# An attention loop with the value product moved to the end of each cycle

## The diff under test

The value product of n - 2 moves from behind the scores to the end of the cycle. The transposed probabilities get four buffers, two for each rank. Transposes of the input, of the router's input, logits and masks move ahead of the projections, and partly to the other bank; the transposed router state moves to the end of the cycle. The factors of rank 0 are computed in their own cycle, those of rank 1 in the next one. ScalarE copies rank 0's transposes after two exponentials and rank 1's after all eight, and moves most small pieces between the ranks. VectorE's and GpSimd's orders follow. The waits of the shared banks are split into `ps_m_free` and `ps_v_free`.

```diff
-        probT = [sb(f"probT{i}", [128, 1024]) for i in range(2)]
+        probT = [sb(f"probT{i}", [128, 1024]) for i in range(4)]
...
 # GpSimd
                 if exists(n - 1):
-                    scaled(n - 1, (p - 1) % PAIRS, 0)
                     scaled(n - 1, (p - 1) % PAIRS, 1)
...
+                scaled(n, p, 0)
...
 # ScalarE
-                for c in range(4):
-                    exp(n, p, 0, c)
-                exp(n, p, 1, 0)
-                exp(n, p, 1, 1)
-                exp(n, p, 1, 2)
+                exp(n, p, 0, 0)
+                exp(n, p, 0, 1)
                 if exists(n - 1):
-                    to_sbuf(n - 1, 0)
...
-                exp(n, p, 1, 3)
+                    to_sbuf(n - 1, (p - 1) % PAIRS, 0)
                 if exists(n + 1):
                     k_evac(n + 1, (p + 1) % PAIRS)
-                if exists(n - 1):
-                    to_sbuf(n - 1, 1)
+                exp(n, p, 0, 2)
+                exp(n, p, 0, 3)
...
                 if q2 is not None and p == 6:
+                    tokens_in(q2)
                     choices_t(q2)
+                if q1 is not None and p == 7:
+                    hidden_tokens(q1)
+                for c in range(4):
+                    exp(n, p, 1, c)
+                if exists(n - 1):
+                    to_sbuf(n - 1, (p - 1) % PAIRS, 1)
...
 # VectorE
+                if exists(n - 3):
+                    masked(n - 3, b if p >= 3 else b - 1)
...
+                maxes(n, p, 0)
                 if exists(n - 1):
-                    factors(n - 1, (p - 1) % PAIRS, b if p >= 1 else b - 1)
...
+                    factors(n - 1, (p - 1) % PAIRS, 1, b if p >= 1 else b - 1)
+                if q2 is not None and p == 7:
+                    masks(q2)
+                maxes(n, p, 1)
...
+                if exists(n + 1):
+                    q_evac(n + 1, (p + 1) % PAIRS, b if p + 1 < PAIRS else b + 1)
...
+                if exists(n + 1):
+                    v_evac(n + 1, (p + 1) % PAIRS)
...
                 if q2 is not None and p == 6:
                     gates(q2)
...
+                factors(n, p, 0, b)
...
 # TensorE
                 scores(n, p)
-                if exists(n - 2):
-                    values(n - 2, (p - 2) % PAIRS, n + 1)
+
+                if exists(n - 3):
+                    pe.wait_ge(s["om_ready"], n - 2)
+                else:
+                    pe.wait_ge(s["v_ready"], n + 1)
+                if q1 is not None and p == 1:
+                    normed_t(q1)
+                if q2 is not None and p == 2:
+                    routed_t(q2)
+                if q2 is not None and p == 3:
+                    router_hidden(q2)
+                if q2 is not None and p == 5:
+                    logits(q2)
                 if q2 is not None and p == 7:
                     masks(q2)
-                    to_keys(n - 1, (p - 1) % PAIRS, 0)
                 if exists(n + 1):
                     ps_m_free(b, p, q2, q1)
...
                     qk_proj((p + 1) % PAIRS)
-                if exists(n - 1) and not (q2 is not None and p == 7):
+                if exists(n - 1):
                     to_keys(n - 1, (p - 1) % PAIRS, 0)
...
+                    ps_v_free(p, q2, q1)
                     v_proj((p + 1) % PAIRS)
                 if exists(n - 1):
                     to_keys(n - 1, (p - 1) % PAIRS, 1)
...
                 if q2 is not None and p == 4:
-                    logits(q2)
+                    router_hidden_t(q2)
                 if q2 is not None and p == 6:
                     choices_t(q2)
                 if q1 is not None and p == 7:
                     hidden_t(q1)
+                if exists(n - 2):
+                    values(n - 2, (p - 2) % PAIRS, n + 2 if exists(n + 1) else n + 1)
...
 # TensorE, the end
-            values(LAST - 1, PAIRS - 2, LAST + 1)
-            pe.wait_ge(s["om_ready"], LAST)
             to_keys(LAST, PAIRS - 1, 0)
             to_keys(LAST, PAIRS - 1, 1)
+            pe.wait_ge(s["om_ready"], LAST - 1)
+            values(LAST - 1, PAIRS - 2, LAST + 1)
+            pe.wait_ge(s["om_ready"], LAST)
             values(LAST, PAIRS - 1, LAST + 1)
```

More of the change, by code:

```diff
@@ L228, in scaled @@
                 u = 2 * (p % 2) + r
-                if r == 0:
-                    pool.wait_ge(s["fac_ready"], n + 1)
+                pool.wait_ge(s["fac_ready"], 2 * n + r + 1)
                 for h in range(2):
@@ L249, in cycle @@
                 n = PAIRS * b + p
+                if q2 is not None and p == 0:
+                    rsqrt(rms, ms, "ms_ready", "rms_ready", q2)
                 if q2 is not None and p == 4:
                     norm_affine(q2)
-                if exists(n - 3):
+                if exists(n - 3) and p != 4:
                     summed(n - 3, (p - 3) % PAIRS, b if p >= 3 else b - 1)
                 if exists(n - 1):
-                    scaled(n - 1, (p - 1) % PAIRS, 0)
                     scaled(n - 1, (p - 1) % PAIRS, 1)
-                if q2 is not None and p == 0:
-                    rsqrt(rms, ms, "ms_ready", "rms_ready", q2)
+                if exists(n - 3) and p == 4:
+                    summed(n - 3, (p - 3) % PAIRS, b)
                 if q1 is not None and p == 0:
@@ L286, in _ @@
             summed(LAST - 2, PAIRS - 3, B - 1)
-            scaled(LAST, PAIRS - 1, 0)
             scaled(LAST, PAIRS - 1, 1)
@@ L305, in normed_t @@
                 act.wait_ge(s["xn_ps"], q + 1)
-                act.activation(x_nT[:, :], ps_m[:, 0:T], ACT.Copy).then_inc(s["xnT_ready"], 1)
+                act.activation(x_nT[:, :], ps_v[:, 0:T], ACT.Copy).then_inc(s["xnT_ready"], 1)
             def forget_input(q):
@@ L333, in router_hidden_t @@
                 act.wait_ge(s["hrT_ps"], q + 1)
-                act.activation(hr_T[:, :], ps_v[:, 0:128], ACT.Relu).then_inc(s["hrT_ready"], 1)
+                act.activation(hr_T[:, :], ps_m[:, 0:128], ACT.Relu).then_inc(s["hrT_ready"], 1)
             def gate_exp(q):
@@ L364, in exp, with to_sbuf @@
                                accum_out=den[:, u * 4 + c:u * 4 + c + 1]).then_inc(s["probs_ready"], 1)
-            def to_sbuf(n, r):
+            def to_sbuf(n, p, r):
                 act.wait_ge(s["pT_ps"], 2 * n + r + 1)
-                act.activation(probT[r][:, :], ps_t[:, :], ACT.Copy).then_inc(s["pT_ready"], 1)
+                act.activation(probT[2 * (p % 2) + r][:, :], ps_t[:, :], ACT.Copy).then_inc(s["pT_ready"], 1)
             def cycle(b, p, q2, q1):
                 n = PAIRS * b + p
-                if q2 is not None and p == 0:
-                    hidden_tokens(q2)
+                if q1 is not None and p == 1:
+                    normed_t(q1)
+                if q2 is not None and p == 2:
+                    routed_t(q2)
                 if q2 is not None and p == 6:
                     gate_exp(q2)
-                if q2 is not None and p == 7:
-                    tokens_in(q2)
-                for c in range(4):
-                    exp(n, p, 0, c)
-                exp(n, p, 1, 0)
-                exp(n, p, 1, 1)
-                exp(n, p, 1, 2)
-                if exists(n - 1):
-                    to_sbuf(n - 1, 0)
[L385 to L388, removed]
-                exp(n, p, 1, 3)
+                exp(n, p, 0, 0)
+                exp(n, p, 0, 1)
+                if exists(n - 1):
+                    to_sbuf(n - 1, (p - 1) % PAIRS, 0)
                 if exists(n + 1):
                     k_evac(n + 1, (p + 1) % PAIRS)
-                if exists(n - 1):
-                    to_sbuf(n - 1, 1)
-                if q1 is not None and p == 0:
-                    normed_t(q1)
+                exp(n, p, 0, 2)
+                exp(n, p, 0, 3)
                 if q1 is not None and p == 1:
@@ L399, in cycle @@
                     output_z(q1)
+                if q2 is not None and p == 4:
+                    router_hidden_t(q2)
                 if q2 is not None and p == 6:
+                    tokens_in(q2)
                     choices_t(q2)
+                if q1 is not None and p == 7:
[4 more added lines that the diff above has]
+                    to_sbuf(n - 1, (p - 1) % PAIRS, 1)
             normed_t(0)
@@ L418, in _ @@
             k_evac(0, 0)
+            hidden_tokens(1)
             for p in range(PAIRS):
@@ L428, in _ @@
             for r in range(2):
-                to_sbuf(LAST, r)
+                to_sbuf(LAST, PAIRS - 1, r)
         @block.vector
@@ L542, in logits @@
                 dve.wait_ge(s["lg_ps"], q + 1)
-                dve.tensor_tensor(tile2(lg[:, :]), tile2(ps_m[:, 0:2 * NE]), over_tiles(rb2_bc[:, :]),
+                dve.tensor_tensor(tile2(lg[:, :]), tile2(ps_v[:, 0:2 * NE]), over_tiles(rb2_bc[:, :]),
                                   ALU.add).then_inc(s["lg_ready"], 1)
@@ L587, in masks @@
                 dve.wait_ge(s["mask_ps"], q + 1)
-                dve.tensor_scalar(seq(mask, q, 2 * T), ps_m[:, :], 1.0, None, ALU.mult).then_inc(s["mask_ready"], 1)
```

(91 more changed lines are left out.)

## The program it belongs to

```python
x = x + rms_norm(o_t * c_t / n_t)               # recurrence over t of the layer-normed input, gates i, f, o, z
h = relu(layernorm(xn @ rW1.T) * ln_g + ln_b)   # router; xn = layernorm(x)
tp, ti = top_k(softmax(h @ rW2.T), 2)
gates = one_hot(ti) * (tp / tp.sum(-1))
for e in range(8):
    q, k, v = (heads(xn @ w[e].T) for w in (qW, kW, vW))        # 16 heads of 8
    p = softmax(q @ k.T / sqrt(8))                              # over all 256 keys
    out += (merge(p @ v) @ oW[e].T) * gates[e]
x = x + out
```

## Baseline

| | |
|---|---|
| median of three runs | 1223.32 us (1222.19 to 1223.37) |
| the profiled execution | 1223.66 us, span 1221.9 us |
| TensorE matmuls busy | 1072.8 us (88%) |
| VectorE busy | 865.5 us (71%) |
| ScalarE busy | 863.3 us (71%) |
| GpSimd busy | 687.1 us (56%) |
| chain that ended last | TensorE 70%, VectorE 12%, ScalarE 11%, issue 6%, GpSimd 1% |

### Its profile

How to read it: one execution, slowest core, us unless ns; L and a number is a source line. 1 busy time by engine, 2 the same in 40 slices (tenths; PEclk the granted TensorE clock), 3 DMA queues, 4 the chain that set the end, 5 groups by cost and what they waited for, 6 DMA issues and landing times.

```text
span 1221.9 us, 25029 instructions
## 1 busy us (share of the span) xinstructions
PE 1072.8 (88%) x8144; PEld 825.5 (68%) x8144; DVE 865.5 (71%) x1956; ACT 863.3 (71%) x2709; POOL 687.1 (56%) x784
## 2 busy tenths in 40 slices
PE   3489989898998989989998998989889898998997
PEld 2367766767676676766767676676766767676775
DVE  5667687686868767687686868767687786757543
ACT  2377678676876867678676877868678676867764
POOL 1256556554656656566554656646566564656554
PEclk9999999999999999999999999999999999999999
DMA  5000000000000000000000000000000000000000
GB/s 171 1 1 2 6 1 1 4 0 4 0 0 4 0 4 0 4 0 0 4 0 4 0 0 4 0 4 0 4 0 0 4 0 4 0 6 1 2 5 6
DMA packets 9470, 7.68 MB, mean 6 GB/s; under 512 B 1880, under 2 KB 8160, under 8 KB 9440
## 3 DMA queue, kind: packets, MB, share of 16 engines
q1 hardware_dynamic: 9008, 7.04, 1.7%
q10 hardware_dynamic: 432, 0.26, 0.1%
HBM read 5.20 MB, written 2.10 MB: 6 GB/s over the span
## 4 chain that ended last, share of the span: by engine, by line
PE 70%; DVE 12%; ACT 11%; issue 6%; POOL 1%; DMA 0%; DVEq 0%; POOLq 0%; ACTq 0%
PE ps_s L822 18%; PE ps_v L846 17%; PE ps_t L834 14%; ACT probT L368 6%; PE ps_m L861 5%; PE ps_m L805 5%; ACT prob L362 4%; PE ps_v L811 3%; PE ps_m L806 3%; DVE negmax L607 2%; DVE run_m L476 2%; PE ps_m L752 1%; DVE eq L562 1%; DVE q_m L596 1%; DVE mask L588 1%
## 5 line engine op out<-in xcount | busy, mean ns | idle before, releaser
L233 POOL TENSOR_TENSOR prob<-prob,fac 128x512 f32<-128x512 f32 x512 | 521.6, 1050 | 226.6 <-DVE fac L618 226.6
L362 ACT ACTIVATE prob<-ps_s,negmax 128x256 f32<-128x256 f32 x1024 | 471.4, 480 | 219.8 <-DVE negmax L607 219.8
L607 DVE TENSOR_REDUCE negmax<-ps_s 128x4 f32<-128x1024 f32 x256 | 301.5, 1219 | 100.5 <-PE ps_s L822 100.4
L368 ACT ACTIVATE probT<-ps_t 128x1024 f32<-128x1024 f32 x256 | 262.5, 1025 | 86.2 <-PE ps_t L834 74.6
L834 PE MATMUL ps_t<-ident,prob 128*128 128x128 f32 x2048 | 268.2, 274 | 55.8 <-ACT probT L368 54.8
L834 PEld LDWEIGHTS ps_t<-ident,prob 128*128 128x128 f32 x2048 | 231.6, 141 | 81.0 <-issue 66.3
L822 PE MATMUL ps_s<-k_m,q_m 64*128 64x256 f32 x2048 | 258.0, 392 | 1.8 <-issue 0.5
L846 PE MATMUL ps_v<-probT,v_m 128*64 128x256 f32 x2048 | 249.7, 386 | 0.2
L822 PEld LDWEIGHTS ps_s<-k_m,q_m 64*128 64x128 f32 x2048 | 189.5, 188 | 43.5 <-issue 23.9
L362 ACT ACTIVATION_READ_ACCUMULATOR prob<-ps_s,negmax 128x1 f32 x1024 | 218.3, 213 | 0.0
L846 PEld LDWEIGHTS ps_v<-probT,v_m 128*64 128x64 f32 x2048 | 135.4, 136 | 98.4 <-issue 42.1
(11 more groups left out here) (105 smaller groups left out, 863.9 us busy)
## 6 DMA issues: line engine op xcount, KB each, us to landing
out<-xs SPq DMA_DIRECT2D x16, 128.0 KB, 1.8
xs<-in_x SPq DMA_DIRECT2D x1, 768.0 KB, 10.0
q_w<-in_qW SPq DMA_DIRECT2D x1, 512.0 KB, 6.4
k_w<-in_kW SPq DMA_DIRECT2D x1, 512.0 KB, 7.3
v_w<-in_vW SPq DMA_DIRECT2D x1, 512.0 KB, 8.1
v_b<-in_vb SPq DMA_DIRECT2D x1, 512.0 KB, 7.6
o_w<-in_oW SPq DMA_DIRECT2D x1, 512.0 KB, 8.6
w_gates<-in_W ACTq DMA_DIRECT2D x1, 256.0 KB, 3.3
```

What stands on the lines that cost most here:

```text
L233: pool.tensor_tensor(pr, pr, bc(fac[:, u * 4 + 2 * h:u * 4 + 2 * h + 2], T), ALU.mult).then_inc(s["scaled_ready"], 1)
L362: act.activation(prob[u][:, c * T:(c + 1) * T], ps_s[r][:, c * T:(c + 1) * T], ACT.Exp, bias=negmax[:, u * 4 + c:u * 4 + c + 1], accum_out ...
L368: act.activation(probT[r][:, :], ps_t[:, :], ACT.Copy).then_inc(s["pT_ready"], 1)
L607: dve.tensor_reduce(negmax[:, u * 4:u * 4 + 4], ps_s[r][:, :].rearrange("p (c k) -> p c k", c=4), AX.X, ALU.max, negate=True).then_inc(s[" ...
```

## Timing with the edit

The edit cost 1.6% of the run time.

The changed kernel takes 1242.33 us (median of 4 runs, 1239.35 to 1242.69) against 1222.76 us for the kernel before (4 runs): a ratio of 1.0157, 95% interval 1.0138 to 1.0177. It is slower by 19.6 us. The profiled execution took 1242.69 us, with a span of 1240.5 us.

What follows compares the result with a forecast made beforehand. TensorE was taken as the bound, busy 1072.8 of 1221.9 us. At full price 1223 - 10 + 16 + 5 = 1234 us; with costs partly hidden, 1223 - 10 + 13 = 1226 us, range 1208 to 1243 us.

Steps and rivals of the forecast that it cites:

- The hole between the transposes: TensorE's 0.76 us wait between rank 0's and rank 1's transposes stays and replaces the router waits; about -10 us in all.
- the three router waits: Value projection waiting for router results in cycles 2, 3 and 4, about 1.15 us each; the 51.4 us go.
- Cycle 7: Almost no hole before; the hole between transposes now appears there, losing 0.76 - 0.19 = 0.57 us per sequence.
- Cycle 2: One of three cycles where the 0.76 us hole replaces a router wait of about 1.15 us, gaining 0.4 us.
- The gates in cycle 6: VectorE's 2.3 us gates come near 7.0 to 7.6 us, TensorE wants them at 6.2; costs 12 to 20 us.
- The costs beside the gates: Split factors, longer ScalarE pieces ahead of rank 1's exponentials and the tail together add some 5 us.
- split factors: Factors computed separately for each rank; one of three parts of some 5 us added.
- longer ScalarE pieces: ScalarE pieces ahead of rank 1's exponentials get longer; one of three parts of some 5 us added.
- the tail: Kernel end with both transposes ahead of the last two values; one of three parts of some 5 us added.
- The discount: Half of the 21 us of costs or less counted as hidden by VectorE and ScalarE slack, leaving 13 us.

## Afterwards

### Why the prediction was right in its direction and too small in its size

The prediction was 1226 us, slower, in a range of 1208 to 1243 us. The kernel took 1242.33 us: the direction held, the range held it only at its edge, and the loss of 19.6 us was forecast as 3. The direction was not luck: without the wait for `x_n`, which the prediction did not have, the kernel still took 1230.11 us, slower than before, with the wait for the gates that it did have. That the range held the time is partly luck, since 12 of the 19.6 us came from a wait that no term named.

**The main cause.** In the new order TensorE wants two results of VectorE before they are there, once in every sequence. It waits 0.87 us for the normalised input `x_n` in cycle 1, and 0.76 us for the gates in cycle 6, whose transpose (the choices) now stands ahead of the value product. `x_n` is late because VectorE does the residual, three steps that add the recurrence's result to the input, behind the factors of rank 0 instead of ahead of them. With the residual moved back ahead of the factors the first wait was gone and the kernel took 1230.11 us, 12.2 us less than the changed kernel. With the choices moved behind the values the second was gone and it took 1228.81 us, 13.5 us less. With both moves it took 1220.17 us, 0.9973 times the kernel before (0.9956 to 0.9989), with the values still at the end of the cycle. So these two waits make more than the whole loss, and the rest of the change is a small gain of about 3 us.

**The hole between the transposes: right.** Both groups of transposes write one bank pair, so the second group waits 0.76 us for ScalarE's copy of the first. The prediction said that the three router waits go, that this hole takes their place in all cycles, and that this gives 10 us. Measured: 51.4 us of router waits went, and the wait for the copy grew by 41.6 us, from 54.8 to 96.4, each time 0.76 us almost without exception. That leaves 9.8 us, and 12.7 with the 2.9 us of waits for the masks in cycle 7, which the prediction had counted too. Putting the query and key projections between the two groups took the wait down to 27.2 us and the kernel to 1199.35 us: the hole is the copy's 1.02 us and its handover, less what TensorE has to do meanwhile. Within that sum the split was less good. Cycle 7 was to lose 0.57 us and took 8.36 us for 8.33: the hole of 0.76 us did come, but the steps around it drew closer, and why was not tested. Cycle 2 was to gain 0.4 us and took 12.73 us in both kernels, where the scores now wait 0.26 us for exponentials.

**The gates in cycle 6: right, at the lower end.** Forecast as 0.8 to 1.4 us a sequence, 12 to 20 us in all; the wait is 0.76 us, 11.1 us in 15 sequences. The gates were there 7.0 us into the cycle, as forecast (7.0 to 7.6). Their duration of 2.3 us was taken from a stretch of the kernel before in which the first step had 0.95 us, beside a GpSimd multiplication that ended at 618.19 (616.16 and 2.03 us); the step ended at 618.22. In the changed kernel GpSimd is done with its multiplication by then, that step takes 0.16 us, and the gates take 1.45 us (702.59 to 704.04).

**The step that failed: a term that was missing.** The costs beside the gates were put at some 5 us, for split factors, longer ScalarE pieces and the tail. The tail cost nothing: 23.5 us from the last cycle's scores in both kernels. The split factors cost nothing that shows, for with them the kernel still came to 1220.17 us. The scores' waits for exponentials, behind the longer ScalarE pieces, are 8.1 us with those of the start. But the wait for `x_n`, 11.9 us, was not in the sum at all. The prediction did not cost the residual, whose place relative to GpSimd had changed. VectorE computes the factors, GpSimd starts its multiplication at once, and what VectorE does next runs beside it: the residual then takes 2.58 us instead of 1.16, the masked values start late, and the normalised input is not ready when the scores end. Placed ahead of the factors, the residual took 1.18 us in the same kernel.

**The discount had no ground either.** The costs of 21 us were cut to 13 because VectorE (71% busy) and ScalarE have slack. The terms that were named measured 11.1 us for the gates, 8.1 us for the exponentials and nothing for the rest, 19 us and not 13; the two waits stand in the trace in full. A mean share of busy time says nothing of the slack at the one point of a cycle where TensorE stands and waits. With the measured terms the sum is 1223 - 10 - 3 + 11 + 8 + 12 = 1241 us: the hole and the router waits, the masks, the gates, the exponentials and `x_n`.

### What to carry to other kernels

When the steps of an engine are regrouped, list for each step the moment at which its consumer now wants it, and look at the one cycle in which it is tight; sum those waits at full price. A step placed right behind the one that wakes GpSimd runs beside GpSimd's work: if it is of a kind that waits for GpSimd (below), cost it as ending when GpSimd's instruction ends, however small it is, or place it ahead. A hole between two uses of one buffer stays as long as the same filler stands between them, whatever moves around it; here filling it was worth 43 us, more than the whole change.

### What the runs showed of the hardware

Some of VectorE's steps that read only SBUF take much longer beside a GpSimd multiplication, and those that read PSUM do not. Mean durations in the changed kernel, by lines (busy us, mean ns); L511 and L514 are the residual, L523 is the router's normalised input, L607 the maxima:

```profile
L523 DVE TENSOR_SCALAR x_n<-xs,mv,rs 128x128 f32 (+1 forms) x32 | 31.4, 1019 | 3.8 <-POOL rs L214 3.8
L511 DVE SCALAR_TENSOR_TENSOR h_tok<-h_tok,rms,scale_bc 128x128 f32<-128x128 f32 x32 | 21.6, 716 | 0.9 <-POOL rms L214 0.9
L514 DVE TENSOR_TENSOR xs<-xs,h_tok 128x256 f32 (+1 forms) x16 | 16.2, 1012 | 2.0
L607 DVE TENSOR_REDUCE negmax<-ps_s 128x4 f32<-128x1024 f32 x256 | 312.8, 1222 | 32.8 <-PE ps_s L822 31.8
```

In the kernel before the means of these four were 372, 339, 425 and 1219 ns. With the residual alone moved ahead of the factors, L511 and L514 had 348 and 426 ns, and L523, which stayed behind them, still had 974.

The extra time is no share of the step's own work; it is the time until GpSimd's instruction ends. Rows of the changed kernel, first a small comparison step with GpSimd idle and beside it, then a reciprocal beside it:

```profile
619.98 0.18 DVE L563 TENSOR_TENSOR eq<-eq,rev 128x16 f32<-128x16 f32 x1
621.48 2.04 POOL L232 TENSOR_TENSOR prob<-prob,fac 128x512 f32<-128x512 f32 x2 [2.17 <-DVE fac L618]
621.52 1.03 DVE L562 TENSOR_TENSOR eq<-lg,best 128x16 f32<-128x16 f32 x1
622.59 0.96 DVE L563 TENSOR_TENSOR eq<-eq,rev 128x16 f32<-128x16 f32 x1
...
630.10 2.35 POOL L232 TENSOR_TENSOR prob<-prob,fac 128x512 f32<-128x512 f32 x2 [1.80 <-DVE fac L618]
630.54 0.53 DVE L490 RECIPROCAL rdn<-dn 128x64 f32<-128x64 f32 x1
```

L563 takes 0.18 us with GpSimd idle and 0.96 us beside it. L562 and L563 end at 622.55 and 623.55 us, each with one of GpSimd's two instructions, which take about 1.04 us each and are over at 623.52. The reciprocal of 128x64 reads only SBUF too, stands wholly beside a multiplication, and takes 0.53 us; its mean is 527 ns for 540 before. So reading only SBUF is not enough to be held up.

The Trainium skill, GPSIMD Engine Reference, Specifications, says that GpSimd shares its SBUF interfaces with VectorE, with contention for VectorE instructions that have two SBUF inputs or run in a two-port mode. The trace agrees for the first kind: L514 has two inputs in SBUF and takes 1012 ns for 425, and the reciprocal with its one input is not slowed. L523 has one input tensor and takes 1019 ns for 372, which fits the second kind, but no row shows in which mode it ran.
